# Handing v over pair by pair, halving the LayerNorm sums, and placing TensorE's loop head

**Profile.** The page is one execution under the profiler, slowest core; times in us unless marked ns, Lnnn a source line. Parts: engine busy times, 40 slices in busy tenths (PEclk is TensorE's granted clock), DMA queues, the critical chain, the costliest instruction groups (busy, mean ns, idle before and its releaser), DMA issues.

```text
span 3117.9 us, 159680 instructions
## 1 busy us (share of the span) xinstructions
PE 2912.0 (93%) x70202; PEld 2101.6 (67%) x70202; DVE 2216.5 (71%) x3405; ACT 1951.8 (63%) x3192; POOL 1733.1 (56%) x624
## 2 busy tenths in 40 slices
PE   6787659999999999999999999999999999999999
PEld 4555436777777777777777777777777777777776
DVE  7999956666666666766676667676766676766665
ACT  4666555666666666666666666666666666666664
POOL 4767665555555555555555555555555555555530
PEclk9988869999999999999999999999999999999999
DMA  8988611222211112222121222221112222121111
GB/s 349 383 340 326 250 42 44 65 64 64 64 54 56 58 58 64 64 64 63 54 62 51 59 64 64 64 61 57 54 54 64 64 64 64 56 62 54 54 44 44
DMA packets 213606, 287.38 MB, mean 92 GB/s; under 512 B 5366, under 2 KB 202104, under 8 KB 202248
## 3 DMA queue, kind: packets, MB, share of 16 engines
q1 hardware_dynamic: 211776, 276.84, 26.1%
q0 software_dynamic: 192, 0.59, 0.1%
q10 hardware_dynamic: 1032, 0.21, 0.0%
HBM read 227.29 MB, written 50.33 MB: 89 GB/s over the span
## 4 chain that ended last, share of the span: by engine, by line
PE 78%; DVE 11%; issue 6%; ACT 2%; POOL 2%; ACTq 0%; DVEq 0%; DMA 0%; POOLq 0%
PE pair L1004 47%; PE pair L1034 11%; PE pair L1020 10%; DVE reg_o L795 4%; PE pair L1056 3%; PE pair L1058 2%; PE pair L1057 2%; PE pair L1044 2%; DVE reg_a L812 2%; DVE pair L882 1%; DVE reg_g L900 1%; DVE reg_v L871 1%; ACT reg_a L652 1%; ACT reg_v L623 1%; DVE reg_g L760 1%
## 5 line engine op out<-in xcount | busy, mean ns | idle before, releaser
L1004 PE MATMUL pair<-wth,reg_v 128*32 128x384 f16 x24576 | 1685.3, 327 | 25.5 <-ACT reg_v L623 17.9
L1004 PE MATMUL pair<-reg_w,reg_v 128*32 128x384 f16 x12288 | 1046.5, 327 | 0.0
L615 ACT ACTIVATE reg_g<-pair,wback 128x384 f32<-128x384 f32 x1024 | 594.3, 580 | 715.4 <-PE pair L1020 714.4
L871 DVE TENSOR_TENSOR reg_v<-pair,reg_v 128x512 f16<-128x512 f32 x768 | 529.4, 690 | 547.9 <-ACT reg_v L623 547.4
L1004 PEld LDWEIGHTS pair<-wth,reg_v 128*32 128x32 f16 x24576 | 679.7, 97 | 332.3 <-ACT reg_v L623 32.6
L900 DVE TENSOR_TENSOR reg_g<-pair,reg_g 128x768 f16<-128x768 f32 x512 | 488.7, 955 | 235.3 <-ACT reg_g L647 234.1
L882 DVE SCALAR_TENSOR_TENSOR pair<-pair,reg_g 128x768 f32<-128x768 f32 x512 | 493.1, 963 | 68.1 <-PE pair L1004 63.7
L647 ACT ACTIVATE reg_g<-pair 128x768 f16<-128x768 f32 x512 | 415.6, 812 | 174.4 <-DVE pair L882 141.0
L623 ACT ACTIVATE reg_v<-pair 128x512 f16<-128x512 f32 x768 | 454.8, 592 | 84.7 <-PE pair L1004 51.7
L491 POOL TENSOR_TENSOR reg_x<-reg_x 128x1512 f16<-128x1512 f32 x64 | 197.3, 3083 | 547.7 <-ACT reg_x L592 547.7
L486 POOL TENSOR_TENSOR ln_rstd<-ln_var,mhalf 128x24 f32<-128x24 f32 x64 | 268.6, 4197 | 320.1 <-DVE ln_var L838 320.1
(11 more groups left out here) (136 smaller groups left out, 4112.2 us busy)
## 6 DMA issues: line engine op xcount, KB each, us to landing
reg_v<-in_x SPq DMA_DIRECT2D x12, 4096.0 KB, 13.0
reg_x<-in_x SPq DMA_DIRECT2D x64, 768.0 KB, 4.8
reg_o<-in_x SPq DMA_DIRECT2D x64, 768.0 KB, 5.0
out<-reg_o SPq DMA_DIRECT2D x64, 768.0 KB, 4.8
reg_x<-in_L_conv_z SPq DMA_DIRECT2D x36, 1024.0 KB, 11.8
reg_z<-in_L_conv_z SPq DMA_DIRECT2D x36, 1024.0 KB, 12.3
mk<-in_L_conv_mask POOLq DMA_DIRECT2D x3, 192.0 KB, 2.8
reg_w<-in_L_conv_w_v ACTq DMA_DIRECT2D x1, 64.0 KB
```

The source lines that it names most:

```text
L615: act.activation(gate[:, s % 2, a, :], ps_g[:, 0:N], ACT.Sigmoid, scale=wback[:, 1:2]).then_inc(g_sb, 1)
L871: dve.tensor_tensor(vl[at].rearrange("p u n -> p (u n)"), ps_vx[i % 2][:, :], vh[at].rearrange("p u n -> p (u n)"), op=ALU.subtract).then_ ...
L1004: last = mm(ps_o[c % 2][32 * j:32 * j + 32, a, :], v[:, b, T * s + k, h * HC:(h + 1) * HC], w[:, k, h, :], start=k == 0 and n == 0, stop=k ...
```

**Starting point.**

| | us |
|---|---|
| median of 3 runs (lowest to highest) | 3118.31 (3116.86 to 3118.91) |
| the profiled execution, its span | 3119.7, 3117.9 |
| PE busy, all of the span | 2912.0 (93%) |
| PE busy in the 2400 us from 600 to 3000 | 2345.3 (390.74 + 488.92 + 488.20 + 488.90 + 488.58) |
| DVE, ACT, POOL busy, all of the span | 2216.5, 1951.8, 1733.1 |
| instruction queue q8 | 583 packets, 9.55 MB, for 159680 instructions |

**Computes.**

```python
# x (1,512,384,64), z (1,384,384,128), mask (1,384,384); 8 heads of 32
xn = group_norm(x, 32 groups)                 # statistics over all rows and positions
logits = layer_norm(z, gamma_z, beta_z) @ w_z + b_z + 1e9*(mask-1)
w = softmax(logits over k)                    # (8, 384, 384), one for all 512 rows
mn = layer_norm(xn, gamma_m, beta_m)
v = mn @ w_v + b_v                            # (512, 384, 8, 32)
o = einsum('bhqk,bskhc->bsqhc', w, v)         # weighted average, row by row
g = sigmoid(mn @ w_g + b_g)
out = x + (o*g) @ w_o + b_o
```

**Modification.** The projection of v runs 7 rows ahead of its use (6 for its third part) and not 9 (8), and it is handed over by pairs of rows: ScalarE's copy of a pair waits for the rows that last held the same place, and TensorE waits at each even row for that pair alone. The projection's waits for the transposed x follow: its second part, which shares a PSUM bank with the transposes, now waits for the copy of the pair after. VectorE's two reductions of a LayerNorm group are cut into two halves each, in two consecutive steps; the mean still comes out in the same step, the variance one step later. TensorE's loop is asked to begin at slot 0 of an instruction fetch block. The diff, cut:

```diff
 LEAD_X = 10
+V_ODD = 7
...
                 step(0, c)
-            with nc.Fori(0, LOOPS, engines=[eng.engine], hint_back_edge=prefetch) as it:
+            with nc.Fori(0, LOOPS, engines=[eng.engine], hint_back_edge=prefetch,
+                         head_slot={eng.engine: 0} if prefetch else None) as it:
...
                     wait(act, v_pe, it, 24, 3 * q + i + 1)
-                    if i == 0 and q % 4 == 0:
-                        wait(act, o_pe, it, PERIOD, 2 * q - R)
+                    if i == 0:
+                        wait(act, o_pe, it, PERIOD, 2 * q - 2 * R + 2)
                     u = 6 * (q % 4) + 2 * i
                     act.activation(vh[:, q // 4 % 2, u:u + 2, :].rearrange("p u n -> p (u n)"), ps_vx[i % 2][:, :],
...
                 if c % 2:
-                    if exists(it, c, 9):
-                        v_hi((c + 9) // 2, 0)
-                elif exists(it, c, 8):
-                    v_hi((c + 8) // 2, 2)
+                    if exists(it, c, V_ODD):
+                        v_hi((c + V_ODD) // 2, 0)
+                elif exists(it, c, V_EVEN):
+                    v_hi((c + V_EVEN) // 2, 2)
                 gate_of(1)
-                if c % 2 and exists(it, c, 9):
-                    v_hi((c + 9) // 2, 1)
+                if c % 2 and exists(it, c, V_ODD):
+                    v_hi((c + V_ODD) // 2, 1)
...
 
-            def mean_of(m):
-                dve.tensor_reduce(ln_sum[:, :], xa[:, m % 2, :, :], axis=AX_X, op=ALU.add).then_inc(ln_summed, 1)
-
-            def variance_of(m):
-                dve.tensor_reduce(ln_ssq[:, :], sq, axis=AX_X, op=ALU.add).then_inc(ln_ssummed, 1)
+            HALF = R * T // 2
+
+            def mean_of(m, half):
+                rows = slice(half * HALF, half * HALF + HALF)
+                dve.tensor_reduce(ln_sum[:, rows], xa[:, m % 2, rows, :], axis=AX_X, op=ALU.add).then_inc(ln_summed, 1)
+
+            def variance_of(half):
+                rows = slice(half * HALF, half * HALF + HALF)
+                dve.tensor_reduce(ln_ssq[:, rows], sq[:, rows, :], axis=AX_X, op=ALU.add).then_inc(ln_ssummed, 1)
...
-                    if exists(it, c, 9):
-                        v_lo((c + 9) // 2, 0)
-                elif exists(it, c, 8):
-                    v_lo((c + 8) // 2, 2)
+                    if exists(it, c, V_ODD):
+                        v_lo((c + V_ODD) // 2, 0)
+                elif exists(it, c, V_EVEN):
+                    v_lo((c + V_EVEN) // 2, 2)
                 if exists(it, c, 0):
                     wait(dve, o_pe, it, PERIOD, c + 1)
                     wait(dve, g_sb, it, 2 * PERIOD, 2 * c + 2)
                     dve.scalar_tensor_tensor(ps_o[c % 2], ps_o[c % 2], 1.0 / W_SCALE, gate[:, c % 2, :, :],
                                              ALU.mult, ALU.mult).then_inc(gated_sb, 1)
+                m = ln_group(it, c, {1: -8, 2: -2}, 20)
+                if m:
+                    wait(dve, ln_scaled, it, 2, m + 1)
+                    mean_of(m, 0)
                 m = ln_group(it, c, {1: -7, 2: -1}, 19)
                 if m:
-                    wait(dve, ln_scaled, it, 2, m + 1)
-                    mean_of(m)
-                    wait(dve, ln_summed, it, 2, m + 1)
+                    mean_of(m, 1)
+                    wait(dve, ln_summed, it, 4, 2 * m + 2)
                     mean_out()
                 m = ln_group(it, c, {1: -5, 2: 1}, 17)
                 if m:
                     wait(dve, ln_squared, it, 2, m + 1)
-                    variance_of(m)
-                    wait(dve, ln_ssummed, it, 2, m + 1)
+                    variance_of(0)
+                m = ln_group(it, c, {1: -4, 2: 2}, 16)
+                if m:
+                    variance_of(1)
+                    wait(dve, ln_ssummed, it, 4, 2 * m + 2)
                     variance_out()
-                if c % 2 and exists(it, c, 9):
-                    v_lo((c + 9) // 2, 1)
+                if c % 2 and exists(it, c, V_ODD):
+                    v_lo((c + V_ODD) // 2, 1)
                 if exists(it, c, 0):
                     wait(dve, ghi_sb, it, PERIOD, c + 1)
                     dve.tensor_tensor(gt[:, c % 4, 1, :, :], ps_o[c % 2], gt[:, c % 4, 0, :, :],
...
                         wait(pe, glo_sb, it, PERIOD, c - 1)
-                        if c % R == 0:
-                            wait(pe, vh_sb, it, 24, 12 * (c // R + 1))
-                            wait(pe, vl_sb, it, 24, 12 * (c // R + 1))
+                        if c % 2 == 0:
+                            wait(pe, vh_sb, it, 24, 3 * (c // 2) + 3)
+                            wait(pe, vl_sb, it, 24, 3 * (c // 2) + 3)
...
 
                 def project(q, i):
-                    if i == 0:
-                        wait(pe, xt_sb, it, R, q + 1)
+                    if i < 2:
+                        known = not isinstance(it, int) or R * it + q + i < S // 2
+                        wait(pe, xt_sb, it, R, q + i + known)
                     if i != 1:
                         wait(pe, vl_sb, it, 24, 3 * q + i // 2)
...
                         wait(pe, xlo_done, it, 2, m + 1)
-                    wait(pe, vl_sb, it, 24, 3 * q - 1)
+                    if q == 1:
+                        pe.wait_ge(xt_sb, 1)
+                    wait(pe, vl_sb, it, 24, 3 * (q - 1) - 1)
                     for u in range(2 * T):
...
                 if c % 2:
-                    if exists(it, c, 9):
-                        project((c + 9) // 2, 0)
-                elif exists(it, c, 8):
-                    project((c + 8) // 2, 2)
+                    if exists(it, c, V_ODD):
+                        project((c + V_ODD) // 2, 0)
+                elif exists(it, c, V_EVEN):
+                    project((c + V_EVEN) // 2, 2)
                 average(1)
                 gate_of(1)
                 if c % 2:
-                    if exists(it, c, 9):
-                        project((c + 9) // 2, 1)
```

More of the change, by code:

```diff
@@ L47 @@
 LEAD_X = 10
+V_ODD = 7
+V_EVEN = 6
 AFTER = 2
@@ L842, in _ @@
             dve.wait_ge(ln_scaled, 1)
-            mean_of(0)
-            dve.wait_ge(ln_summed, 1)
+            mean_of(0, 0)
+            mean_of(0, 1)
+            dve.wait_ge(ln_summed, 2)
             mean_out()
@@ L855, in _ @@
             variance_of(0)
-            dve.wait_ge(ln_ssummed, 1)
+            variance_of(1)
+            dve.wait_ge(ln_ssummed, 2)
             variance_out()
@@ L1073, in step @@
                 if c % 2:
-                    if exists(it, c, 9):
-                        project((c + 9) // 2, 1)
+                    if exists(it, c, V_ODD):
+                        project((c + V_ODD) // 2, 1)
                 else:
```

**Predicted.** TensorE was taken to set the time, with only about 55 us idle to win from 600 to 3000 us. The sum was 3118 - 17 - 11 + 1 = 3091 us, range 3074 to 3109.

**After the run.** New time over old: 1.0228, so slower.

The changed kernel took 3188.46 us (median of 4, 3186.12 to 3192.73) and the kernel before 3117.96 us: a ratio of 1.0228, interval 1.021 to 1.0246. It is 70 us slower, where 27 us were to be won. The profiled execution took 3192.73 us with a span of 3190.9; from 600 to 3000 us PE is busy for 2301.7 us (382.21 + 478.32 + 480.77 + 480.88 + 479.47) and not 2345.3, at a granted clock of 0.97 to 0.98 in each stretch and not 1.00.

A forecast was written before the change was run, and what follows sets the result against it.

The forecast's parts named there:

- the wait at the first average: At the loop's back edge: two waits put down to copies of v, 25.6 us in 28 cases, not removed by pairs.
- A head at slot 0 leaves a whole block, some 5 us of work, to fetch the next.: TensorE's issue wait 51 matmuls into the loop body: head at slot 0 takes off 17 of 18.2 us.
- The other side: Back edge: prefetch misses or comes late, about 2 us more each trip, about 3165 us; chance of slower 0.07.
- 11.2 us for the waits behind v and the LayerNorm sums: TensorE's last two waits, 6.9 and 4.3 us: halved reductions, freer copy and later-wanted transpose take nearly all.

**Why the prediction was wrong.**

The main cause is the place of the branch that closes TensorE's loop. Instructions are fetched in blocks of 256, and a slot is a place in a block. With the loop's head put at slot 0, and a body of 17 blocks and 12 instructions, that branch lies at slot 11, at the very start of a block. The fetch of the head's block then begins when there is next to nothing left to run. The branch takes 3.5 us (0.45 us where the block is there in time), TensorE stands for 3.5 us at each back edge, and after it the granted clock is 0.50, so that in the trip looked at 36 matmuls take 3.07 us and not 1.46. With the slot alone changed from 0 to 148, about where the kernel before has it, the same kernel took 3077.47 us and not 3188.46, and slot 0 alone made the kernel before 72 us slower (3186.73 to 3114.85). With the head kept at slot 0 and the body 96 instructions shorter (part of the output's matmuls left out for odd rows), so that the branch lay at slot 171, the idle time at the head was 0.25 us.

- **Right: the wait at the first average is the back edge.** The prediction read two waits, 25.6 us in 28 cases, as the back edge although the profile names copies of v. With slot 0 alone, and v as before, that wait became one of 86.5 us named issue.
- **Wrong, the step that failed: "A head at slot 0 leaves a whole block, some 5 us of work, to fetch the next. So I take off 17 of the 18.2 us."** The stall on issue 51 matmuls behind the head, 18.2 us in 29 trips, did go. But the slot of the head fixes the slot of the branch too, as the body has a set length, and the prediction left the 25.6 us at the back edge as they were. They became 98.4 us, 3.5 us a trip. It had counted the instructions from the head to the stall, and not those from the block's start to the branch.
- **The other side was named and priced too low.** A missed prefetch of 2 us a trip, about 3165 us, was given 7 in 100. The idle time at the head grew by 2.6 us a trip (3.5 less 0.9) and the issue stall of 0.6 us went, which makes 2.0 us net. The half clock then adds about 1.5 us a trip, and the prediction had no term for it: the trip grew by 2.8 us (83.2 to 86.0) although the rest of the change took 0.75 us off it (next point).
- **Right in kind, too small: 11.2 us for the waits behind v and the LayerNorm sums.** With the head at slot 148 in both, the change took 37 us off (3114.85 to 3077.47), 1.3 us a trip. About 0.75 us of it are the two waits that the prediction meant, of the output for VectorE and, 3 us later, of the projection for the transposed x. The profile of the kernel before puts 0.24 and 0.15 us of idle time a trip there, 11.2 us in all, but two pairs of rows took 20.88 us across them (1574.42 to 1595.30 us in the chain) where two others take 20.13. So the idle time shown in front of a matmul undercounted here, 0.39 us for 0.75; ends of matmuls are modelled in the profile, which may be why. The rest is a shorter stop at the back edge, 0.2 us and not 0.9 (the two add up to slightly more than the 1.3 us), with the branch 8 slots further on; 8 instructions are some 0.15 us of work, so most of that stays unexplained, and the prediction had not forecast it.
- **Why these 37 us don't show at slot 0.** With their heads at slot 0 the changed kernel and the kernel before took 3188.46 and 3186.73 us. The change still removes the 0.75 us a trip, but its stop at the head is 0.4 us longer (3.5 and 3.1 us) and the slow stretch behind it too (36 matmuls in 3.07 and 2.67 us, in one trip of each). Why the stop is longer, with the branch 8 slots later, was not settled.

**What to carry to other kernels.**

In an unrolled loop of many blocks count both distances: from the head to the end of its block, and from the start of the last block to the branch. Here a back edge was cheap when both left about 3 us of work, and moving the head only trades one against the other; another length of the body (16 blocks and 172 instructions with the head at slot 0) made both stalls small at once. The record of the closing branch tells the two cases apart: 0.45 us here when the head's block was there, up to 3.9 us when it was not. When a wait at a loop's head names another engine, see whether the instruction named is one that the head needs.

**What the runs showed of the hardware.**

- A packet of instructions was of use about 3 us (3.1 to 3.3 us by bins of 0.25 us) after it showed in the instruction queue; a stall on issue came wherever TensorE reached its block sooner, at the head (3.5 us) or 14 or 51 matmuls behind it (2.0 and 0.6 us). The Trainium skill, Runtime: NRT & Kernel Launch, section Instruction fetch mechanics, says that instructions are refilled in blocks of 256 and that a taken branch to a block that isn't held stops until it is fetched. The traces agree: the packets are of 16 KB, and the branch took 3.5 us in the two kernels where it lies at slots 3 and 11. They show besides, as far as unmarked packets can, that the hint at the top of the loop does not start the fetch: a trip over 18 blocks had 18 packets and none more, and the one before the restart came only when TensorE was near the branch, 0.5 us after its last matmul in the changed kernel.
- The granted clock fell to 0.50 to 0.58 behind stalls of 2.4, 2.9 and 3.7 us, and stayed at 1.00 behind stalls of 0.9, 0.8 and 0.5 us. The stall of 3.7 us so cost about 5.3 us of its trip (3.73, and 3.07 less 1.46). The Trainium skill, TensorE: Matmul & The Clock Gate, Part 1, says that the gate knows a half rate and a full one only; the stretches that lie wholly in either state show 0.50 and 1.00.
